# A search over expert scores: 30 one-bit steps on VectorE, or 15 rounds of three thresholds on VectorE and ScalarE

## The diff under test

The positive floats are read as integers of 30 bits and split into the upper 16 and the lower 14 bits, each kept negated or plain as a float. Each round tries three thresholds at once and so settles two bits: eight rounds on the upper part, then, after the two parts are joined, seven on the lower part. VectorE counts one threshold; ScalarE counts the other two as sums of Sign, and TensorE adds all three columns in one matmul. The rounds stand at every second place of the former 30 steps.

```diff
-NBITS = 30
+LOW = 14
+ROUNDS = 15
+HIGH_ROUNDS = 8
+UNITS = tuple(4.0 ** (HIGH_ROUNDS - 1 - r) * 2 ** LOW for r in range(HIGH_ROUNDS)) + tuple(
+    4.0 ** (ROUNDS - 1 - r) for r in range(HIGH_ROUNDS, ROUNDS))
+NWORK = 2 * ROUNDS
...
-        bits = sb("bits", [P, NBITS], I32)
+        steps = sb("steps", [P, ROUNDS, 3])
...
-                def update(j):
-
-                    after(v, total_ready, j)
-                    V.scalar_tensor_tensor(kept[:, :], pU[1][:, 0:1], CAP - 0.5, cand[:, :],
-                                           ALU.is_ge, ALU.mult).then_inc(searched, 1)
-                    after(v, searched, j * 3 - 1)
-                    V.tensor_tensor(cur[:, :], cur[:, :], kept[:, :], ALU.max).then_inc(searched, 1)
-                    after(v, searched, j * 3)
-
-                def search_step(j):
-                    if j:
-                        update(j)
-                    V.tensor_tensor(cand[:, :].bitcast(I32), cur[:, :].bitcast(I32), bits[:, j:j + 1],
-                                    ALU.bitwise_or).then_inc(searched, 1)
-                    after(v, searched, j * 3 + 1)
-                    V.tensor_scalar(gt, score, cand[:, :], None, ALU.is_ge, ALU.add,
+                link = Count(linked, v)
+
+                def narrow(r):
+
+                    v.wait_ge(total_ready, r)
+                    link.step(V.tensor_scalar(met[:, :], pU[1][:, 0:3], -6.0 * CAP - 1.0, 0.0, ALU.is_ge, ALU.add,
+                                              accum_out=passed[:, :]))
+                    link.step(V.tensor_scalar(base[:, r % 2:r % 2 + 1], passed[:, :], -UNITS[r - 1],
+                                              base[:, (r - 1) % 2:(r - 1) % 2 + 1], ALU.mult, ALU.add))
+
+                def search_round(r):
+                    if r:
+                        narrow(r)
+                    now = base[:, r % 2:r % 2 + 1]
+                    if r == HIGH_ROUNDS:
+                        link.step(V.tensor_scalar(passed[:, :], now, -0.5 * 2 ** LOW, None, ALU.add))
+                        link.sig(V.scalar_tensor_tensor(eq, eq, passed[:, :], eqc, ALU.subtract, ALU.subtract))
+                        link.step(V.memset(now, 0.5))
+                    V.tensor_scalar(thr[:, :], steps[:, r, :], now, None, ALU.add).then_inc(thr_ready, 1)
+                    v.wait_ge(thr_ready, r + 1)
+                    V.tensor_scalar(gt, eq, thr[:, 0:1], -0.5 * SEG - 1.5 * P - 0.0625, ALU.is_le, ALU.add,
                                     accum_out=cnt[:, 0:1]).then_inc(count_ready, 1)
 
-                link = Count(linked, v)
-
                 def choose():
 
-                    update(NBITS)
-                    link.sig(V.tensor_scalar(gt, score, cur[:, :], None, ALU.is_gt, ALU.add, accum_out=cnt[:, 0:1]))
-                    link.step(V.tensor_scalar(eq, score, cur[:, :], None, ALU.is_equal, ALU.add,
+                    narrow(ROUNDS)
+                    least = passed[:, :]
+                    link.step(V.tensor_scalar(least, base[:, ROUNDS % 2:ROUNDS % 2 + 1], -0.5, None, ALU.add))
+                    link.step(V.tensor_scalar(gt, eq, least, None, ALU.is_lt, ALU.add, accum_out=cnt[:, 0:1]))
+                    link.step(V.tensor_scalar(eq, eq, least, None, ALU.is_equal, ALU.add,
                                               accum_out=cnt[:, 1:2]))
...
+                    link.sig(V.tensor_scalar(gt.bitcast(I32), score.bitcast(I32), LOW, None, ALU.logical_shift_right))
+                    link.step(V.tensor_scalar(junk.bitcast(I32), score.bitcast(I32), 2 ** LOW - 1, None,
+                                              ALU.bitwise_and))
+                    link.sig(V.tensor_scalar(eq, gt.bitcast(I32), -(2.0 ** LOW), None, ALU.mult))
+                    link.step(V.tensor_copy(eqc, junk.bitcast(I32)))
...
-                for j in range(NBITS):
-                    search_step(j)
+                for j in range(NWORK):
+                    if j % 2 == 0:
+                        search_round(j // 2)
...
+                def signs(r):
+
+                    act.wait_ge(thr_ready, r + 1)
+                    for i in (1, 2):
+                        ins = A.activation(junk.bitcast(F16)[:, (i - 1) * SEG:i * SEG], eq, ACT.Sign, scale=-1.0, bias=thr[:, i:i + 1],
+                                           accum_out=cnt[:, i:i + 1])
+                    ins.then_inc(signs_counted, 1)
...
                 hT_out(0)
+                signs(0)
                 hT_out(1)
                 hrows(2, 2)
                 act.wait_ge(consts_loaded, 16 * (len(const_loads) - NFIRST))
                 take_v(0)
                 hT_out(2)
                 hT_out(3)
+                signs(1)
                 hT_out(4)
                 hT_out(5)
                 take_r(0)
                 take_k(0)
                 hT_out(6)
+                signs(2)
                 hT_out(7)
                 tanh(0)
                 decay(0)
-                gate_next(0)
-                for j in range(6, NBITS):
+                for j in range(6, NWORK):
                     n, r = (j - 6) // 3, (j - 6) % 3
+                    if j % 2 == 0:
+                        signs(j // 2)
+                    if j == 6:
+                        gate_next(0)
...
-                    if r == 0:
+                    if r == 0 and n == 0:
                         shared_step(n, 0)
                     if r == 1 and n:
+                        shared_step(n, 0)
                         shared_out(n - 1)
                     if r == 2:
                         shared_step(n, 1)
...
-                def total(j):
-
-                    after(pe, count_ready, j + 1)
-                    X.matmul(pU[1][:, 0:1], segones[:, :], cnt[:, 0:1], start=True, stop=True).then_inc(total_ready, 1)
+                def total(r):
+
+                    pe.wait_ge(count_ready, r + 1)
+                    pe.wait_ge(signs_counted, r + 1)
+                    X.matmul(pU[1][:, 0:3], segones[:, :], cnt[:, 0:3], start=True, stop=True).then_inc(total_ready, 1)
...
-    c["bits"] = np.ascontiguousarray(np.broadcast_to(1 << np.arange(NBITS - 1, -1, -1), (P, NBITS)), np.int32)
+    c["steps"] = np.ascontiguousarray(np.broadcast_to(-np.array(UNITS)[:, None] * np.arange(1, 4), (P, ROUNDS, 3)), f)
```

More of the change, by code:

```diff
@@ L113, in build @@
         minus_half = sb("minus_half", [P, NT])
-        cur = sb("cur", [P, 1])
-        cand = sb("cand", [P, 1])
-        kept = sb("kept", [P, 1])
+        base = sb("base", [P, 2])
+        thr = sb("thr", [P, 3])
+        met = sb("met", [P, 3])
+        passed = sb("passed", [P, 1])
         cnt = sb("cnt", [P, 4])
@@ L196, in build @@
             (w_rkvg[:, :, :], d["w_rkvg"]), (w_a[:, :], d["w_a"]), (w_b[:, :], d["w_b"]),
-            (headones[:, :], d["headones"]), (segones[:, :], d["segones"]), (bits[:, :], d["bits"]),
+            (headones[:, :], d["headones"]), (segones[:, :], d["segones"]), (steps[:, :, :], d["steps"]),
             (center[:, :], d["center"]), (selv[:, :, :], d["selv"]), (sh_gu[:, :, :], d["sh_gu"]),
@@ L275, in build @@
         h2_ready = sem("h2_ready")
-        searched = sem("searched")
+        thr_ready = sem("thr_ready")
+        signs_counted = sem("signs_counted")
         count_ready = sem("count_ready")
@@ L651, in number @@
                 def number():
-                    v.wait_ge(total_ready, NBITS + 1)
+                    v.wait_ge(total_ready, ROUNDS + 1)
                     link.step(V.tensor_scalar(lim[:, 0:1], pU[1][:, 0:1], -1.0, float(CAP), ALU.mult, ALU.add))
@@ L664, in place @@
                 def place():
-                    v.wait_ge(total_ready, NBITS + 2)
+                    v.wait_ge(total_ready, ROUNDS + 2)
                     link.step(V.tensor_scalar(lim[:, 0:1], pU[1][:, 4:5], TOK - 1.0, None, ALU.add))
@@ L782, in _ @@
                 link.sig(V.memset(hT[:, :, 0:1], 0.0))
-                link.sig(V.memset(cur[:, :], 0.0))
+                link.sig(V.memset(base[:, 0:1], 0.5 * 2 ** LOW))
                 link.step(V.memset(gate_pad, 0.0))
@@ L1225, in bias_sum @@
                     ins.then_inc(pY_made, 1)
-                def total(j):
-                    after(pe, count_ready, j + 1)
-                    X.matmul(pU[1][:, 0:1], segones[:, :], cnt[:, 0:1], start=True, stop=True).then_inc(total_ready, 1)
+                def total(r):
+                    pe.wait_ge(count_ready, r + 1)
+                    pe.wait_ge(signs_counted, r + 1)
+                    X.matmul(pU[1][:, 0:3], segones[:, :], cnt[:, 0:3], start=True, stop=True).then_inc(total_ready, 1)
                 def sums():
-                    pe.wait_ge(count_ready, NBITS + 1)
+                    pe.wait_ge(count_ready, ROUNDS + 1)
                     X.matmul(pU[1][:, 0:2], segones[:, :], cnt[:, 0:2], start=True, stop=True)
@@ L1238, in offsets @@
                 def offsets():
-                    pe.wait_ge(count_ready, NBITS + 2)
+                    pe.wait_ge(count_ready, ROUNDS + 2)
```

(5 more changed lines are left out.)

## What the kernel has to compute

```python
scores = sigmoid(h @ gate_w.T)                 # 4096 tokens x 16 experts
cap = ceil(T / E * TOP_K)                      # 512
topk_score, topk_ids = top_k(scores.T, cap)    # the 512 best tokens of each expert
xin = h[topk_ids]
eo = silu(xin @ gw + gb) * (xin @ up_w + up_b)
eo = (eo @ down_w + down_b) * topk_score
out = zeros.at[topk_ids].add(eo)
shared = (silu(x @ sh_gate_w.T) * (x @ sh_up_w.T)) @ sh_down_w.T
# recurrent block, per head of 8 channels, over time:
#   o = r . (S + u k v);  S = decay * S + k v
```

## Where the time went without the edit

| what | value |
|---|---|
| time, median of 3 runs | 594.36 us (593.31 to 595.61) |
| the profiled execution: its own time | 592.56 us |
| the profiled execution: span | 590.7 us |
| PE, DVE, ACT, POOL busy | 75%, 74%, 42%, 62% of the span |
| search, from the first count to the last update | 33.9 to 124.3 us |
| granted TensorE clock, mean of the span | 0.914 |
| DVE busy from 90 to 124 us | 30.3 of 34.0 us |
| ACT busy from 90 to 124 us | 9.2 of 34.0 us |
| PE busy from 90 to 124 us | 26.2 of 34.0 us |

### Profiler output for the unedited kernel

The page is one execution under the profiler, slowest core; times in us unless marked ns, Lnnn a source line. Parts: engine busy times, 40 slices in busy tenths (PEclk is TensorE's granted clock), DMA queues, the critical chain, the costliest instruction groups (busy, mean ns, idle before and its releaser), DMA issues. The chain is left out here.

```text
span 590.7 us, 6236 instructions
## 1 busy us (share of the span) xinstructions
PE 444.3 (75%) x2090; PEld 261.7 (44%) x2090; DVE 439.8 (74%) x759; ACT 248.1 (42%) x364; POOL 366.4 (62%) x261
## 2 busy tenths in 40 slices
PE   1878787775758699869879977987987987999200
PEld 0453354544623446527435553743544555565100
DVE  7497999989849986996897799689778668143046
ACT  4483533221226356444535644453563551545011
POOL 4951833530086887697687879769768874244425
PEclk9977999997869999989989997998999899999755
DMA  8207660001447127614822931571492242232254
GB/s 220 63 1 163 176 143 1 0 2 36 138 135 172 64 29 181 152 13 116 173 65 37 216 104 15 145 176 31 87 188 81 29 105 73 49 72 19 18 143 142
DMA packets 46657, 55.70 MB, mean 94 GB/s; under 512 B 4705, under 2 KB 38945, under 8 KB 45601
## 3 DMA queue, kind: packets, MB, share of 16 engines
q1 hardware_dynamic: 35360, 46.37, 29.4%
q0 software_dynamic: 11264, 8.92, 10.9%
HBM read 42.43 MB, written 12.85 MB: 94 GB/s over the span
## 5 line engine op out<-in xcount | busy, mean ns | idle before, releaser
L431 POOL DMA_INDIRECT moe_sum<-y,idx x64 | 123.1, 1924 | 49.4 <-DVE y L739 35.2
L410 POOL TENSOR_TENSOR state<-state,k_sb 128x512 f32<-128x512 f32 x64 | 95.2, 1506 | 26.8 <-issue 26.7
L551 DVE TENSOR_TENSOR_SCAN state<-dec,state 128x512 f32<-128x512 f32 x64 | 109.5, 1710 | 0.6 <-issue 0.6
L1000 ACT ACTIVATE second<-pG,ex_bias 128x512 f32<-128x512 f32 x64 | 44.1, 690 | 91.4 <-PE pU L1297 91.3
L732 DVE SCALAR_TENSOR_TENSOR second<-pU,ex_bias,second 128x512 f32<-128x512 f32 x64 | 48.0, 749 | 45.8 <-PE pY L1306 28.4
L1296 PE MATMUL pG<-second 128*128 128x512 f32 x128 | 71.2, 640 | 2.1 <-DVE second L732 2.0
L1297 PE MATMUL pU<-second 128*128 128x512 f32 x128 | 69.6, 627 | 0.0
L1306 PE MATMUL pY<-second 128*128 128x128 f32 x512 | 60.5, 276 | 12.0 <-DVE second L732 12.0
L1306 PEld LDWEIGHTS pY<-second 128*128 128x128 f32 x512 | 59.0, 192 | 22.2 <-DVE second L732 18.6
L560 DVE TENSOR_TENSOR rs<-r,state 128x512 f32<-128x512 f32 x64 | 53.6, 838 | 8.1 <-PE pO L1150 7.1
L422 POOL DMA_INDIRECT second<-row_table,idx x32 | 33.9, 1058 | 41.2 <-DVE idx L723 32.6
(11 more groups left out here) (166 smaller groups left out, 786.1 us busy)
## 6 DMA issues: line engine op xcount, KB each, us to landing
state<-v_dram SPq DMA_DIRECT2D x8, 2048.0 KB, 12.8
second<-in_ex_gu SPq DMA_DIRECT2D x16, 512.0 KB, 3.5
second<-in_ex_dn SPq DMA_DIRECT2D x16, 256.0 KB, 4.1
row_table<-xa SPq DMA_DIRECT2D x8, 288.0 KB, 8.7
state<-in_x SPq DMA_DIRECT2D x4, 512.0 KB, 5.8
v_dram<-v_sb SPq DMA_DIRECT2D x8, 256.0 KB
moe_sum<-y SPq DMA_DIRECT2D x8, 256.0 KB, 2.3
xa<-in_x SPq DMA_DIRECT2D x8, 256.0 KB, 13.2
```

What stands on the lines that cost most here:

```text
L410: G.tensor_tensor(kvS[:, i, 1:SEG + 1], vb[:, VPOS[i], :], k_sb, ALU.mult).then_inc(kv_ready, 1)
L431: G.indirect_dma_start(moe_sum[:, :], bass.IndirectOffsetOnAxis(ap=idx[:, e * NB + q:e * NB + q + 1], axis=0), y[:, e % 2, q, :], None, co ...
L551: V.tensor_tensor_scan(kvS[:, i, 1:SEG + 1], dec[c % 2], kvS[:, i, 1:SEG + 1], kvS[:, i, 0:1], ALU.mult, ALU.add).then_inc(scan_done, 1)
L1000: A.activation(sg[:, f % 2, :], pG[f % 2][:, :], ACT.Silu, bias=ex_bias[:, 0, e * NF + f:e * NF + f + 1]).then_inc(sg_ready, 1)
```

## Timing with the edit

The edit cost 3.2% of the run time.

The changed kernel takes 614.27 us (median of 4 runs, 611.09 to 614.69) where the kernel before took 594.65 us in the same comparison: a ratio of 1.032, 95% interval 1.028 to 1.036. It is slower by 19.6 us; 600 us had been forecast, in a range that ended at 609. The profiled execution took 614.33 us with a span of 612.5 us, 21.8 us above the span before.

What follows compares the result with a forecast made beforehand. The stretch from 33 to 124 us, ahead of the expert work, was taken to move the kernel's end, with TensorE's in-order queue filling most of a block: 594.4 + 4 (blocks) + 4 (head) - 2 (early blocks) = 600 us, range 590 to 609.

Steps and rivals of the forecast that it cites:

- What bounds the stretch: Shared expert beside the search: TensorE's in-order queue already takes most of a block, so little of VectorE's some 25 us counts.
- the mechanism of the loss: Search rounds: TensorE's total waits for ScalarE's pair of passes, queued behind work that waits for TensorE; exposed waits 2.2 and 2.7 us.
- the early blocks: Early shared-expert blocks, slowed before by VectorE's stretched two-operand updates: they give back about 2 us.
- two blocks at about 18 us: Shared expert, two blocks (three rounds): about 18 us where two took 17.0; over seven intervals some +4 us.
- The head: Up to the first Silu: first signs delay the copy of transposed rows, next rounds push table loads and decay; some +4 us.
- The split of the scores: Before the first signs: splitting the scores takes about 1.7 us of VectorE, part of the later start.
- The other side of the forecast: Shared-expert blocks: signs fall into ScalarE's idle time, each block drops to 7.5 us, about 587 us; faster by over 0.5%: 0.19.

## Looking back

### Why the prediction had the direction right and the size wrong

In what follows the signs are the two passes by which ScalarE counts its two thresholds of a round, the total is TensorE's small matmul that adds the counts of that round, and the stretch is the time from the first Silu of the shared expert's first block of 512 tokens to that of its eighth and last block. It holds seven intervals between blocks and took 67.84 us before the change and 87.20 us after it.

**The main cause.** The kernel became 19.6 us slower because TensorE's total had to wait for ScalarE's signs, and those stood in ScalarE's queue behind work that itself waited for TensorE. In the stretch of the changed kernel that is 22.2 us of idle TensorE in 7 rounds. With the signs alone moved up in ScalarE's queue the wait fell to 1.8 us and the kernel took 599.7 us, against 593.4 for the kernel before on that chip. With 30 such passes added to the kernel before, and nothing waiting for them, it took 594.7 us.

**What bounds the stretch: right in kind.** The forecast said that little of VectorE's saving lies on a path of its own, as TensorE's in-order queue already takes most of a block. VectorE's busy time in the stretch fell by 25 us, about the forecast's figure for the whole search, and none of it reached the end: VectorE then waited 48.1 us of the stretch for the totals. The forecast also had the mechanism of the loss: it says that the total waits for the signs, and that these stand behind work that waits for TensorE. The sizes failed. For the stretch it had +4 us from the waits and -2 us from the early blocks; the stretch became 19.4 us longer. Here are its first two intervals, the next three and the last two, before and then after (length, busy times, and the granted TensorE clock as the third number from the end):

```profile
56.00:79.35 23.35, 18.67 (x71) 9.59 (x71) 22.40 (x41) 10.86 (x17) 17.58 (x13) 1.00 0.75 186
79.35:106.82 27.47, 21.66 (x104) 13.50 (x104) 25.91 (x63) 8.47 (x16) 9.31 (x7) 1.00 0.16 34
106.82:123.84 17.02, 12.83 (x61) 8.24 (x60) 14.42 (x37) 5.32 (x10) 8.43 (x6) 1.00 0.01 1
```

```profile
58.52:87.93 29.41, 20.60 (x64) 10.36 (x62) 13.37 (x26) 15.19 (x29) 17.22 (x13) 0.83 0.72 173
87.93:125.19 37.26, 25.16 (x94) 12.79 (x94) 17.59 (x49) 15.46 (x37) 9.22 (x7) 0.86 0.00 1
125.19:145.72 20.53, 12.06 (x54) 7.26 (x54) 6.58 (x23) 9.52 (x22) 7.50 (x6) 1.00 0.00 0
```

**The term that failed: two blocks at about 18 us.** The forecast counted, for two blocks of the shared expert, 7.8 us of up-projections, 4.0 of down-projections, one wait of 1.2 for the single bank that the up-projections share, and two waits for signs of 2.2 and 2.7 (four up-projections at its own 1.9 us would be 7.6, a small slip). That is 1 us more than the 17.0 us that two late blocks took before, or +4 us over the stretch. The last two intervals of the stretch, where the clock was granted in full, took 20.5 us: the two waits for signs were 2.73 and 3.16 us, and the bank wait came twice (1.33 and 1.27). 7.8 + 4.0 + 5.9 + 2.6 = 20.3. So at the full clock the term was too small by 2.5 us for two blocks. What sets the wait of 3.16 us is that the first Silu of a block must wait for the down-projection of the block before, not only for its own up-projection, and the signs stand behind that Silu. Whether the forecast had this wait in view for its 2.7 us cannot be seen from it. The three intervals ahead of these grew from 27.5 to 37.3 us, 9.8 us. At the rate of the last two it would be 5.3 us; matmuls lengthened by a lower clock, told of next, add up to 4.1 us in these three.

**What the forecast left out: the clock.** It gave no price to TensorE's clock and no reason for that. TensorE, idle in the waits for signs, was granted less clock: 0.88 over the stretch, where it had 1.00. These are the matmuls after the longest of the waits, in the timeline of the changed kernel:

```profile
80.82 0.56 PE L1264 MATMUL pU<-cnt,segones 128*128 128x3 f32 x2 [5.00 <-ACT tmp L1036]
81.24 2.06 PE L1157 MATMUL pR<-mix,w_rkvg 128*128 128x512 f32 x2
83.09 1.91 PE L1236 MATMUL pG<-xnT,sh_gu 128*128 128x512 f32 x2
```

The projections took 2.06 and 1.91 us, where the same forms take 1.10 and 1.02 late in the stretch. From 92.2 to 98.9 us, where they are as long, the granted clock is 0.50, the 1.2 GHz level; from 126.4 to 133.0 us it is 1.00, the 2.4 GHz level. Ten such lengthened rows in the stretch add up to 7.7 us, none of them in its last two intervals. With matmuls put into the waits, which kept the clock at 0.96, the stretch shrank by 4.8 us and the kernel took 609.6 us, so the clock is a real but minor share, and a consequence of the waits.

**The early blocks: the wrong sign.** The forecast had them give back 2 us, since VectorE's stretched updates had slowed them. The first two intervals took 29.4 us instead of 23.4, so 6.1 us more. One wait for signs was 5.00 us long there, behind two table loads of 1.28 us and the decay's two passes in ScalarE's queue, another was 2.30 us, and half of the lengthened matmuls lie there.

**The head: right in kind, and priced too high.** The forecast had the first Silu 4 us later, as the first signs delay a copy in ScalarE's queue; the copy began 3.2 us later and that Silu 2.5 us later (58.52 for 56.00 us). The split of the scores took 2.4 us of VectorE, where 1.7 was forecast.

**The other side of the forecast.** It named the case that the signs fall into ScalarE's idle time, with 587 us, as each block would then take 7.5 us. With the signs moved up in ScalarE's queue the waits for them nearly vanish, and the time is 599.7, not 587. Two late blocks took 16.79 us then, 8.4 us each: TensorE's own work and the waits for the bank remain, four of 1.04 to 1.33 us in these two blocks. The whole stretch took 69.96 us against 67.84 before. With all three thresholds counted by VectorE the kernel took 597.9 us. So half the rounds gave nothing in either placement.

**A pass and its place in the queue, beside the Trainium skill.** The 30 passes took 722 ns in the mean, plus 201 ns for the accumulator read behind each. By the formula of the Trainium skill's page "ScalarE: Activation LUTs", section "What ACT_TABLE_LOAD costs", an ACTIVATE over 512 elements with its bias as a pointer operand takes an estimated (512 + 335) / 1.2 = 706 ns; the trace agrees within 16 ns. In the late blocks, signs whose threshold was there at about 132.2 us began at 136.55, after the Silu that stood before them. The Trainium skill's page "TensorE: Matmul & The Clock Gate", section "Architectural detail: the array is 16× 32×32, not 1× 128×128", says that ScalarE's queue is a strict FIFO; the trace agrees, by that delay of 4.3 us.

**What stays open.** With the signs moved up the kernel is still 6.3 us above the kernel before. In its profile the index lists were ready only 1.25 us later (162.91 for 161.66 us), where they were 19.0 us later in the changed kernel; the other 4.9 us of its span came in the expert phase, whose code is the same. In the other kernels that phase was longer than in the kernel before by 0.5 to 2.8 us. Why it differs was not tried, and one profile of each kernel does not show how much of it is the spread from run to run. So the place of the signs is shown as the cause of what the search stretch lost; the cause of these last microseconds is not shown.

### What to carry to other kernels

Work moved to an engine with idle time is not free if another engine waits for its result: ask what stands ahead of it in that engine's queue, and whether that waits for the very engine that will wait for the result. Before shifting a load between engines, find which engine's queue carries the stretch; here taking 25 us off VectorE freed nothing, since TensorE's chain with ScalarE was as long: even with the waits for the signs nearly gone the stretch took 70.0 us, against 67.8 before. When you count such a loop by hand, write down the semaphores of each instruction ahead of the moved one, not only its duration, and price the clock that TensorE loses in each new wait.

### What the runs showed of the hardware

- A ScalarE pass of 512 elements with an accumulator took 0.72 us and its accumulator read 0.20; two in a row held the engine for about 1.5 us (136.55 to 138.08 us), as the read and the next pass began just before the pass ahead had ended. The Sign passes between Silu, Exp and Tanh brought no table load: both kernels have 56 of them, of 1.28 us each.
- With seven waits of 2.3 to 5.0 us TensorE's mean granted clock in the stretch from the shared expert's first block to its last fell from 1.00 to 0.88; with 1.85 us of matmuls put into each it was 0.96. Not every such wait did it: the matmuls after the wait of 3.16 us that ended at 138.22 us took 1.10 and 1.02 us, as at the full clock.
- VectorE's making of the three thresholds, 128x3 elements, took 0.23 to 0.29 us in 12 of 15 rounds and 0.78, 1.31 and 1.18 us in three of the earlier ones. So small operations stretched in the changed kernel too; in the kernel before, the update of 128x1 elements took 0.65 to 1.21 us in 8 of 30 steps and 0.16 us in most.
